# First block in plain fp32 matmuls, with the rows put into its output banks by an identity product

**Profiler page.** How to read it: one execution, slowest core, us unless ns; L and a number is a source line. 1 busy time by engine, 2 the same in 40 slices (tenths; PEclk the granted TensorE clock), 3 DMA queues, 4 the chain that set the end, 5 groups by cost and what they waited for, 6 DMA issues and landing times.

```text
span 187.9 us, 3378 instructions
## 1 busy us (share of the span) xinstructions
PE 146.1 (78%) x1012; PEld 131.3 (70%) x1012; DVE 119.2 (63%) x361; ACT 90.3 (48%) x211; POOL 71.2 (38%) x94
## 2 busy tenths in 40 slices
PE   4966489797268889999559969999999999994000
PEld 2964378796166679889357769999999998883000
DVE  3975456686917588678897588656654654168900
ACT  3605354656152668329810354656554755179400
POOL 4175510400110200000006757787777766405460
PEclk9999756999955999999975999999999999999555
DMA  4546100016300099542221323323343320094120
GB/s 118 192 86 229 53 28 0 3 57 196 133 0 3 0 285 311 162 133 64 92 109 54 91 84 91 108 87 99 91 100 83 112 105 7 2 312 187 59 95 17
DMA packets 8018, 18.97 MB, mean 101 GB/s; under 512 B 1887, under 2 KB 2912, under 8 KB 8002
## 3 DMA queue, kind: packets, MB, share of 16 engines
q1 hardware_dynamic: 5026, 11.55, 19.2%
q0 software_dynamic: 2976, 7.22, 13.2%
HBM read 14.56 MB, written 5.11 MB: 105 GB/s over the span
## 4 chain that ended last, share of the span: by engine, by line
PE 55%; DVE 19%; ACT 10%; issue 6%; DMA 4%; POOL 2%; POOLq 1%; ACTq 0%; DVEq 0%
PE tp L1136 19%; PE yall L1136 15%; PE z L1136 9%; PE yall L1361 3%; PE z L1164 3%; DMA xs<-x_in_dram,tok 2%; ACT yall L732 2%; DMA stage<-ws_dram 2%; POOL out_dram L539 2%; DVE work L1055 2%; DVE xt_lo L854 1%; DVE ws_lo L812 1%; DVE st L816 1%; ACT xn L554 1%; DVE xr L949 1%
## 5 line engine op out<-in xcount | busy, mean ns | idle before, releaser
L1136 PE MATMUL yall<-w_hi,h_hi 128*128 (+1 forms) x68 | 22.1, 332 | 5.4 <-ACT h_hi L577 5.4
L529 POOL DMA_INDIRECT rows_out<-yp,row x23 | 22.9, 997 | 8.7 <-issue 5.2
L492 POOL DMA_INDIRECT xr<-rows_in,src x9 | 9.2, 1026 | 38.5 <-DVE src L1046 36.1
L484 POOL TENSOR_TENSOR rstd<-ve,half_neg 128x2 f32<-128x2 f32 x8 | 5.6, 706 | 37.7 <-DVE ve L844 25.7
L1136 PE MATMUL yall<-w_lo,h_hi 128*128 (+1 forms) x68 | 19.1, 287 | 0.0
L1095 DVE TENSOR_TENSOR hp<-sp_,tp 128x176 f32<-128x176 f32 x23 | 7.8, 337 | 17.0 <-ACT sp_ L693 16.9
L661 ACT ACTIVATE work<-z 128x512 f32<-128x512 f32 (+1 forms) x12 | 7.1, 594 | 22.2 <-PE tp L1136 21.9
L1136 PEld LDWEIGHTS yall<-w_hi,h_hi 128*128 128x128 f32 x68 | 13.4, 197 | 5.7 <-ACT h_hi L577 5.6
L492 POOL DMA_INDIRECT stage<-rows_in,src x14 | 13.7, 977 | 5.6 <-issue 3.7
L1055 DVE TENSOR_TENSOR work<-work,tp 128x512 f32<-128x512 f32 x10 | 6.9, 687 | 13.9 <-ACT work L661 8.6
L1136 PE MATMUL tp<-w_hi,h_hi 128*128 x46 | 15.3, 333 | 0.0
(11 more groups left out here) (219 smaller groups left out, 455.1 us busy)
## 6 DMA issues: line engine op xcount, KB each, us to landing
stage<-wx_dram SPq DMA_DIRECT2D x8, 608.0 KB, 3.9
stage<-ws_dram SPq DMA_DIRECT2D x6, 384.0 KB, 3.5
stage<-rows_out SPq DMA_DIRECT2D x3, 512.0 KB, 4.6
stage<-ctx_t_dram SPq DMA_DIRECT2D x4, 256.0 KB, 4.2
rows_in<-xn SPq DMA_DIRECT2D x2, 512.0 KB
xr<-rows_out SPq DMA_DIRECT2D x1, 512.0 KB, 7.0
rows_out<-yp,row POOLq DMA_INDIRECT x23, 2.4
stage<-rows_in,src POOLq DMA_INDIRECT x14, 3.0
```

The costliest lines, as they stand in the source:

```text
L492: nc.gpsimd.indirect_dma_start(out=row_buf(j), out_offset=None, in_=rows_in, in_offset=bass.IndirectOffsetOnAxis(ap=src[:, j:j + 1].bitcas ...
L529: nc.gpsimd.indirect_dma_start(out=rows_out, out_offset=bass.IndirectOffsetOnAxis(ap=row[:, j:j + 1].bitcast(U32), axis=0), in_=yp[:, j % ...
L1136: return nc.tensor.matmul(ps, lhs, rhs, start=start, stop=stop, skip_group_check=True)
```

**Timings so far.**

| What | Value |
|---|---|
| median of 3 runs | 190.67 us (189.6 to 190.75) |
| profiled execution | 189.63 us, span 187.9 us |
| busy: TensorE / its weight loads | 146.1 us (78%) / 131.3 us (70%) |
| busy: VectorE / ScalarE / GpSimd | 119.2 us (63%) / 90.3 us (48%) / 71.2 us (38%) |
| mean granted TensorE clock | 0.891 |

**Computes.**

```
x = x + expert1(layernorm(x), token_id)      # first block: 4 experts, chosen by the token's id;
                                             # silu(x W^T) * (x W^T), then W again; W = context[e], 256 x 256
x = x + ffn(layernorm(x))                    # second block: router, softmax, top 2 of 8 experts (176 wide),
                                             # and a shared part (704 wide) with a sigmoid gate
```

**Change tried.** The first block's products take the fp32 rows, activations and context weights as they are, one matmul for each half of the contraction where there were three. An identity matmul puts each gathered row tile into its output bank, where the down products add to it; `statistics2` and the normalization read that bank, and ScalarE copies it to `xs` later. VectorE centres the rows of the first norm in place of ScalarE; GpSimd takes over the small products of the deviations and the copies of the three tiles in which an expert begins. The transposes of the second norm's first four tiles stand between the last passes of the first block, and the step ("t", 0) is gone. The context stays in the staging buffers, and the first seven weight pieces go to other buffers, so their loads and parts stand earlier in the lists.

```diff
-    return ([("t", 0, 0)] + sh[0][:2] + [("t", 1, 0)] + sh[0][2:3] + [("r", 0, 0)] + sh[0][3:4]
+    return (sh[0][:2] + [("t", 1, 0)] + sh[0][2:3] + [("r", 0, 0)] + sh[0][3:4]
...
-X_AT = {0: (2, 3), 1: (4,), 2: (5,), 3: (6,), 4: (7,)}
+X_AT = {0: (2,), 1: (3,), 2: (4, 5), 3: (6,), 4: (7,)}
+
+STATS_AT = {0: (3,), 1: (4, 5), 2: (6,), 3: (7,)}
...
-HI_AT = {1: [1], 2: [2], 8: [3], 9: [4], 10: [5]}
-LO_AT = {6: [0], 7: [1], 8: [2], 10: [3]}
-HI_STEPS = {UNITS[u]: 6 + u for u in range(8)}
-LO_STEPS = {T_STEPS[0]: 4, **{UNITS[u]: 5 + u for u in range(9)}}
+NORM_AT = {10: (0, 1), 11: (2, 3)}
+N_AT = {10: (0, 1), 11: (2, 3)}
+HI_AT = {-1: [0, 1], 1: [2], 2: [3], 4: [4], 5: [5], 6: [6]}
+LO_AT = {-1: [0], 1: [1], 3: [2], 4: [3], 5: [4], 6: [5], 7: [6]}
+HI_STEPS = {UNITS[u]: 7 + u for u in range(7)}
+LO_STEPS = {UNITS[u]: 7 + u for u in range(7)}
...
+            def keep_rows(b):
+                nc.scalar.copy(xs[:, 2 * b:2 * b + 2], yall[:, b].rearrange("p (t d) -> p t d", t=2)).then_inc(added1, 1)
...
             def statistics(t):
                 dve.wait_ge(x_in[t], 16)
                 link(nc.vector.bn_stats(st[:, t], xs[:, t]))
-                link(nc.vector.bn_aggr(mv[:, t], st[:, t]))
-                nc.vector.tensor_scalar(ve[:, t:t + 1], mv[:, t, 1:2], EPS, None, ALU.add).then_inc(mv_ok, 1)
-                nc.vector.tensor_scalar(minus[:, t:t + 1], mv[:, t, 0:1], -1.0, None, ALU.mult).then_inc(mean_ok, 1)
+                nc.vector.bn_aggr(mv[:, t], st[:, t]).then_inc(mv_ok, 1)
+                dve.wait_ge(mv_ok, t + 1)
+                nc.vector.tensor_scalar(xn[:, t], xs[:, t], mv[:, t, 0:1], None, ALU.subtract).then_inc(xn_ok, 1)
...
             def statistics2(t):
                 b = t // 2
-                nc.vector.tensor_tensor(xs[:, t:t + 2], yall[:, b].rearrange("p (t d) -> p t d", t=2),
-                                        xs[:, t:t + 2], ALU.add).then_inc(added1, 1)
-                dve.wait_ge(added1, b + 1)
-                nc.vector.bn_stats(st[:, t], xs[:, t])
-                link(nc.vector.bn_stats(st[:, t + 1], xs[:, t + 1]))
+                nc.vector.bn_stats(st[:, t], yall[:, b, 0:D])
+                link(nc.vector.bn_stats(st[:, t + 1], yall[:, b, D:2 * D]))
...
+            def residual(t):
+                pe.wait_ge(x_in[t], 16)
+                add(yflat[:, t * D:(t + 1) * D], ident[:], xs[:, t], start=t % 2 == 0)
...
             def up1(q):
...
                 for k in range(KD):
-                    add(z, x_hi[:, k], w[k][0], start=k == 0)
-                    add(z, x_hi[:, k], w[k][1])
...
-                for k in range(KD):
-                    last = add(z, x_lo[:, k], w[k][0], stop=k == KD - 1)
+                    last = add(zb[q % 2][:, 0:D], rows_t1[:, k], w[k], start=k == 0, stop=k == KD - 1)
                 last.then_inc(up1_ok, 1)
...
             def down1(q):
...
                 for k in range(KD):
-                    add(y, hq_hi[:, q % RING, k], w[k][0])
-                    add(y, hq_hi[:, q % RING, k], w[k][1])
-                pe.wait_ge(half_lo, HALVED["h", q] + 1)
-                for k in range(KD):
-                    last = add(y, hq_lo[:, q % RING, k], w[k][0])
+                    last = add(y, ht1[:, q % YP, k], w[k])
                 last.then_inc(pair_ok, 1)
...
-            for b in range(4):
-                nc.tensor.matmul(yall[:, b], ones[:], zeros, start=True, stop=True)
...
             for t in range(X_FIRST):
+                residual(t)
                 turn("x", t)
                 warm(WAIT_TILE)
...
                 for t in X_AT.get(q, ()):
+                    residual(t)
                     turn("x", t)
                 if 1 <= q <= NP:
                     turn("h", q - 1)
+                for t in N_AT.get(q, ()):
+                    turn("n", t)
                 if q >= 2:
                     down1(q - 2)
```

More of the change, by code:

```diff
@@ L70 @@
 NSTAGE = 3
-LEAD = 2
 RX = 8
@@ L89 @@
 UNITS = [i for i, s in enumerate(STEPS) if s[0] == "us"]
-T_STEPS = [i for i, s in enumerate(STEPS) if s[0] == "t"]
+T_STEP = STEPS.index(("t", 1, 0))
 P_STEP = STEPS.index(("p", 0, 0))
@@ L159, in halvings @@
             order.append(("h", q - 1))
+        order += [("n", t) for t in N_AT.get(q, ())]
     return order
-HALVED = {what: n for n, what in enumerate(halvings())}
-POWERS = {3: (0, 2), 5: (2, 4), 7: (4, 6)}
+TURNED = {what: n for n, what in enumerate(turns())}
+POWERS = {4: (0, 2), 6: (2, 4), 7: (4, 6)}
 def program(nc, x, ids, ctx_t, ws, wx, gate, out):
@@ L187, in program @@
         stage = sb("stage", [P, NSTAGE, WX], F32)
-        ctx_raw = stage[:, 1:3].rearrange("p s c -> p (s c)")[:, 0:W1].rearrange("p (e c) -> p e c", e=E1)
+        flat_stage = stage[:].rearrange("p s c -> p (s c)")
+        ctx_raw = flat_stage[:, NSTAGE * WX - W1:].rearrange("p (e c) -> p e c", e=E1)
         xs = sb("xs", [P, NT, D], F32)
@@ L248, in program @@
         h_lo = sb("h_lo", [P, RING, HALF], F32R)
-        hq_hi, hq_lo = [a[:, :, 0:D].rearrange("p r (k n) -> p r k n", k=KD) for a in (h_hi, h_lo)]
-        xe_hi, xe_lo = [a[:, 0:E1 - 1, D:2 * D].rearrange("p e (k n) -> p e k n", k=KD) for a in (h_hi, h_lo)]
-        zeros = xr[:, 0].bitcast(BF16)
+        xt1 = xn[:].rearrange("p t (k n) -> p t k n", k=KD)
+        xe = work[:, 0:E1 - 1, D:2 * D].rearrange("p e (k n) -> p e k n", k=KD)
         xp_hi, xp_lo = [a[:, :, 0:D].rearrange("p r (k n) -> p r k n", k=KD) for a in (h_hi, h_lo)]
@@ L259, in program @@
         yp = sb("yp", [P, YP, D], F32)
+        ht1 = yp[:].rearrange("p r (k n) -> p r k n", k=KD)
         ident = sb("ident", [P, P], F32)
@@ L324, in program @@
         g_in = sem("g_in")
-        stage_in = [sem(f"stage_in{i}") for i in range(NSTAGE)]
+        stage_in = [sem(f"stage_in{n}") for n in range(NSTG)]
         consts = sem("consts")
@@ L345, in program @@
         turned = sem("turned")
-        half_hi = sem("half_hi")
-        half_lo = sem("half_lo")
+        copied = sem("copied")
+        nhi_ok = sem("nhi_ok")
+        nlo_ok = sem("nlo_ok")
+        mask_ok = sem("mask_ok")
+        ve_ok = sem("ve_ok")
+        begun_ok = sem("begun_ok")
+        xe_ok = sem("xe_ok")
+        share_e_ok = sem("share_e_ok")
         up1_ok = sem("up1_ok")
@@ L391, in program, with stage_buf @@
         stored = sem("stored")
-        LATE = NSTG - -(-W1 // WX)
         def ring(j):
             return (NPRE + j % 3) % RING
+        def stage_buf(n):
+            small = [flat_stage[:, 0:WT], flat_stage[:, WT:2 * WT]]
+            rows = xr[:].rearrange("p r d -> p (r d)")
+            early = [small[0], small[1], rows[:, 5 * D:5 * D + WT], rows[:, 0:WT], small[0], small[1], rows[:, 0:WX]]
+            return early[n] if n < len(early) else stage[:, (n - len(early)) % NSTAGE]
         def stage_views(n):
-            raw = stage[:, n % NSTAGE]
+            raw = stage_buf(n)
             if n < NJS:
-                return ws[n], raw[:, 0:WT], ws_hi[:, n], ws_lo[:, n]
+                return ws[n], raw, ws_hi[:, n], ws_lo[:, n]
             e = n - NJS
@@ L430, in _ @@
             sp.dma_start(g_raw[:], gate).then_inc(g_in, 16)
+            freed = {4: 1, 5: 2, 6: 4, 7: 6, 10: 8, 11: 9, 12: 10, 13: 11}
             for n in range(NSTG):
[L432 to L435, removed]
+                if n in freed:
+                    sp.wait_ge(lo_ok, freed[n])
+                if n == 3:
+                    sp.wait_ge(mask_ok, 1)
+                if n == 8:
+                    sp.wait_ge(pair_ok, NP)
                 view, dst, _, _ = stage_views(n)
-                sp.dma_start(dst, view).then_inc(stage_in[n % NSTAGE], 16)
+                sp.dma_start(dst, view).then_inc(stage_in[n], 16)
                 for h in range(2):
@@ L479, in _, with deviations @@
                                     base=0, pattern=[[-1, P]], channel_multiplier=1).then_inc(consts, 1)
-            def deviations(t, end, n):
-                pool.wait_ge(mv_ok, n * NT + end)
+            powers = [0]
+            def deviations(t, end):
+                pool.wait_ge(mv_ok, end)
+                nc.gpsimd.tensor_scalar(ve[:, t:end], mv[:, t:end, 1], EPS, None, ALU.add).then_inc(ve_ok, 1)
+                powers[0] += 1
+                pool.wait_ge(ve_ok, powers[0])
                 nc.gpsimd.tensor_tensor(rstd[:, t:end], ve[:, t:end], half_neg[:, t:end],
@@ L485, in deviations, with deviations2 @@
                                         ALU.pow).then_inc(rstd_ok, end - t)
+                pool.wait_ge(rstd_ok, end)
+                pool.wait_ge(mask_ok, 1)
+                nc.gpsimd.tensor_tensor(share[:, t:end], rstd[:, t:end], mask[:, t:end],
+                                        ALU.mult).then_inc(share_ok, end - t)
+            def deviations2(t):
+                pool.wait_ge(mv_ok, NT + t + 2)
+                nc.gpsimd.tensor_tensor(rstd[:, t:t + 2], ve[:, t:t + 2], half_neg[:, t:t + 2],
+                                        ALU.pow).then_inc(rstd_ok, 2)
```

(177 more changed lines are left out.)

67 lines of the change are left out of this document (15 added, 52 removed).

**Forecast.** TensorE was to bound the first block: start near 16.5 us, 27 work, 5 half clock, 3 waiting, so units at 51 to 52 against 57.59 (6 us); 2 more from units' clock: gain 8, 182.5 us, range 176 to 190.

**Effect.** The edit saved 5.2% of the run time.

| | before | after |
|---|---|---|
| median | 190.36 us (4 runs) | 181.13 us (4 runs, 179.19 to 181.46) |
| ratio | | 0.9477, 95% interval 0.9421 to 0.9532 |
| profiled execution / span | 189.63 / 187.9 us | 181.46 / 179.6 us |
| busy TensorE / VectorE / ScalarE / GpSimd | 146.1 / 119.2 / 90.3 / 71.2 us | 145.6 / 107.8 / 86.4 / 77.1 us |
| mean granted TensorE clock | 0.891 | 0.927 |

Faster by 9.2 us, with TensorE busy as long as before. The kernel before took 190.36, 190.56 and 190.83 us in the three series of runs.

The account below looks back on a forecast made before the run.

Parts of the forecast that it names:

- TensorE becomes the limit: First block: matrix work rises from 20 to 27 us at full clock, a plain fp32 256-column product allowed 0.44 us.
- My 27 us of matrix work: First block: TensorE's products, transposes and identity products total 27 us at full clock, against 20 before.
- the second norm's chain: Between the first block and the shared units: TensorE waits about 3 us for it.
- Some 5 us at half clock in the tiles: First block: some 5 us more for a half-clock stretch like 21 to 31 us in the kernel before.
- 51 to 52: Start of the shared units, in us, against 57.59 before: 6 us won.
- Two us more from units at full clock: Shared units: first six products took 2.90 us at half clock; full clock should save about 2 us more.
- the experts behind are unchanged: Behind the shared units: router and experts stay unchanged, so the gain ahead of them, 8 us, is kept.
- a cost in my sum: First block: the identity product adds 0.44 us of TensorE work for each of 8 row tiles.
- The slower side: First block: plain fp32 leaves the clock at half, 27 us become 54, time about 202 us; slower had chance 0.11.

**Why the prediction was right, and which terms were off.**

**The cause.** The change made the kernel 9.2 us faster (190.36 to 181.13 us) because it took VectorE's small pieces out of the chain on which every tile of the first block hung, and let the second norm start early; TensorE was busy as long as before (145.6 against 146.1 us). Two stretches won time in the traces: the row tiles, from the first up product to the first extra pass, which is one of the three for tiles in which an expert begins (19.00 to 13.82 us), and the tail, from the first block's last up product to the shared units, the second block's first products (13.75 to 9.36 us). With VectorE's low parts of rows and activations alone put back as dead work, the kernel took 186.3 us, 5.1 us more, and 3.8 of the 5.2 us won in the row tiles were gone. With the second norm's first statistics, and the normalization and transposes that follow them, put back one pass later it took 185.34 us, 4.2 us more, and 3.0 of the 4.4 us won in the tail were gone. With the identity product alone undone (banks opened with zeros, rows added by VectorE) it took 184.79 us, 3.7 us more. The three overlap, so their sum is more than the gain. What the centring on VectorE, the small products on GpSimd and the earlier places of the weight parts are worth was not tested alone.

**TensorE becomes the limit: right, with the price right.** I allowed 0.44 us for a plain fp32 product of 256 columns. It measured 0.43 (0.86 us for a pair), against 0.70 / 6 = 0.117 us for one product of the parts. The Trainium skill's page "FP8 and Floating Point Precision", section "TensorE Precision Notes", gives four passes for true FP32; the trace agrees, with a factor of 3.7. TensorE was busy 12.22 of 13.80 us in the row tiles, where it had been 13.25 of 19.00, and all of the 9.84 us of the five passes behind them. Those passes, where it was already fed before, lose 1.23 us (8.61 to 9.84): plain fp32 is the dearer product for TensorE, and pays only through what it frees elsewhere. My 27 us of matrix work held: from the first up product to the units TensorE was busy 28.8 us, which is about 27 us at full clock (an estimate, less the 1.7 us of the next paragraph). Of the 4.2 us that it was idle there, 2.5 were spent on the second norm's chain, for which I had allowed 3; 1.5 were a wait for GpSimd's copy of the first extra pass's rows, which I had not counted.

**Some 5 us at half clock in the tiles: wrong in place and size.** The clock stayed at 1.00 through all tiles. It fell after a wait of 2.1 us in the tail, near 44 us: it was 0.52 from 44 to 47 us and 0.87 from 47 to 49 us, which cost about 1.7 us (an estimate: 3.0 x 0.48 + 2.0 x 0.13). The units started at 49.01 us; I had 51 to 52.

**Two us more from units at full clock: won, and lost again.** The first two shared units took 5.84 us instead of 7.65. Then TensorE waited 2.0 us for the first unit's activation, because ScalarE normalized four tiles, copied two banks and made the high parts of a weight piece first, and it came back at half clock. From the units to the router it is 15.98 us, against 15.85 before. With the high and low parts of the last seven weight pieces one unit later this wait was 0.9 us, the clock stayed full, and the kernel took 177.15 us. My step from the units to "the experts behind are unchanged" skipped a wait that the faster units would run into. The two misses, 2 to 3 us too late and 2 us too much, cancelled by luck; that is why 182.5 us lay so near 181.13.

**The identity product: a cost in my sum, a gain in fact.** I counted its 0.44 us per tile on TensorE as added work, beside the removed row addition. It takes two VectorE additions of 0.68 us out of the chain to the second norm, which is 0.8 us in the tail (10.15 us without it, 9.36 with it). The kernel without it also started the first extra pass 1.0 us later, behind a last row gather that took 1.84 us instead of 1.09. Whether that belongs to the identity product is not shown, so its full worth of 3.7 us is measured but only in part explained.

**The slower side did not come:** with plain fp32 products the clock was 1.00 in the tiles and in the five passes behind them. Nor does the clock explain the gain: with TensorE kept busy by dummy products in the kernel before, the tiles ran at full clock throughout and the time did not change (ratio 0.9976, 0.9933 to 1.0020). The order of the statistics alone, given to the kernel before, brought 0.9826 (187.79 us): about a third of the gain, since TensorE then waited 4.6 us for the last gated product, which VectorE makes behind the statistics, in place of the old wait of 5.4 us.

**What to carry to other kernels.**

Splitting fp32 into high and low parts saves time on TensorE (0.70 against 0.86 us here) and spends it on the engines that make the parts. Where tiles are short and TensorE waits for operands, as here, look at the chain of pieces between two products of one tile, not at busy shares (VectorE was busy only 10.87 of 19.00 us while its pieces held up the row tiles). A piece moved earlier in an engine's list delays what stands behind it, so the pieces to take out are those that nobody needs. When a stage gets faster, read which wait its successor will hit: here the weight parts, one unit too early in ScalarE's and VectorE's lists, cost 4 us.

**What the runs showed that I had not expected.**

TensorE's clock fell twice in the kernel after, each time behind a wait: after 2.1 us in the tail it was 0.52 from 44 to 47 us, and after 2.0 us behind the units it was 0.51 from 57.7 to 60.5 us and 0.77 from there to 62. The second stretch, too, cost about 1.7 us by these clocks (an estimate), so each of the two waits cost nearly twice its length. Dummy products held the clock at 1.00 for 19 us of waiting tiles and gave back only 0.3 us. Four opening products of 512 columns ahead of the token sort made the first gather 0.8 us later, and yet the first rows were there no later; what delayed the first extra pass of that kernel was its last gather, which started on time and took 0.75 us longer.
